# Taps of the first three blocks on TensorE, with other early transfers and signals, in a two-layer recurrence

### What is the reference?

```python
# layer 0: causal convolution with 16 taps, the same for all sequences, then a diagonal recurrence
conv = conv_b + sum(x_pad[:, k:k+L, :] * cond[k] for k in range(16))
proj = conv @ Wp + bp                       # (16, 256, 128)
B_t, C_t = softplus(proj[..., :64]), tanh(proj[..., 64:])
u = x @ Ws + bs
state = decay * state + dt * B_t * u        # over the 256 steps, from 0
x = x + (C_t * state) @ Wo + bo
# layer 1: a recurrence with a full matrix
h = tanh(h @ Wh + x[:, t] @ Wx + b)         # over the 256 steps, from cond
x = x + h                                   # all in float32
```

### What does the change do?

The warm-up matmuls become six with 256 columns instead of eight with 128. Blocks 0, 1 and 2 have all 16 taps on TensorE, so `tap_of_second`, `join_second` and the taps of block 2 on VectorE go; block 1's sum is copied out of PSUM by ScalarE, block 2's by VectorE. The diagonals are made in four parts, by channel half. Early transfers: the second half of block 0's slots is split over two queues, block 2's slots become an `early` pair, x arrives by single blocks for blocks 0 and 1, and `x_now` of block 2 is a copy by GpSimd out of `x_sb`. In the loop the pieces set no semaphores: whoever waited for a piece now waits for a step's matmuls behind it (`mm_ready[0]`). The prologue's `project` and `inputs` of block 0 use weights 64 wide. The last half's sum with h is on VectorE, in two parts (seven steps, then one).

```diff
-GROUPS = [4, 3] + [2] * (BLOCKS - 2)
-EARLY = 2
+GROUPS = [4, 4, 4] + [2] * (BLOCKS - 3)
+EARLY = 3
...
+        def wait_steps(engine, n, s):
+            engine.wait_ge(mm_ready[0], STEPS * n + s + 1)
+
+        def wait_summed(engine, k, n):
+            if n < 3:
+                engine.wait_ge(conv_summed[k], n + 1)
+            else:
+                wait_steps(engine, n - 3, 5 if k else 3)
+
+        def wait_projected(engine, n):
+            if n < 2:
+                engine.wait_ge(z_ready, n + 1)
+            else:
+                wait_steps(engine, n - 2, 13)
+
+        def wait_outputs(engine, n):
+            if n < 1:
+                engine.wait_ge(output_ready, n + 1)
+            else:
+                wait_steps(engine, n - 1, 10)
...
             load_early(0, 0)
-            load_x(0)
+            load_early_half()
+            load_x_early(0)
             load_early(1, 0)
             load_early(1, 1)
-            load_third(0)
-            load_x_block(2, x_in[1])
+            load_early(2, 0)
+            load_x_early(1)
             sp.dma_start(Wxh_sb[:, :, :, :].rearrange("p w k n -> p (w k n)"), Wxh).then_inc(Wxh_in, 16)
-            load_third(1)
+            load_early(2, 1)
             load_slots(3)
-            load_x_now(2)
-            load_x_block(3, x_fourth_in)
+            load_x(1)
...
             carry(0)
+            copy_x_now()
             for n in range(BLOCKS):
                 if n + 1 < BLOCKS:
                     carry(n + 1)
                 add_h(2 * n)
-                add_h(2 * n + 1)
+                if n + 1 < BLOCKS:
+                    add_h(2 * n + 1)
...
             for m in range(2):
                 prefill(m)
+            evacuate(1, 0)
+            evacuate(1, 1)
             absolutes(1)
...
             def conv_early(n, k):
-                pe.wait_ge(early_in[n][k], 16)
-                if n:
-                    pe.wait_ge(conv_ready[k], 16 * n)
-                to = conv_ps[k].rearrange("p j (h n) -> p h j n", n=CHUNK)
-                for g in range(GROUPS[n]):
-                    if n + k == 0 and g % 2 == 0:
-                        pe.wait_ge(diag_ready, g // 2 + 1)
+                pe.wait_ge(early_in[n][k], 16 * (2 if n == 0 and k == 1 else 1))
+                if n == 1:
+                    pe.wait_ge(conv_ready[k], 16)
+                to = conv_ps[k] if n < 2 else rec_ps[1][k][:, 0:COLS].rearrange("p (j n) -> p j n", j=2)
+                to = to.rearrange("p j (h n) -> p h j n", n=CHUNK)
+                for g in range(4):
+                    if n == 0 and g % 2 == 0:
+                        pe.wait_ge(diag_ready, 2 * k + g // 2 + 1)
...
-            for i in range(8):
-                last = nc.tensor.matmul(rec_ps[0][i % 2][:, 0:HCOLS], zeros[:, :], zeros[:, :],
+            for i in range(6):
+                last = nc.tensor.matmul(rec_ps[0][i % 2][:, 0:2 * P].rearrange("p (a n) -> p a n", a=2), zeros[:, :],
+                                        zeros[:, :].unsqueeze(1).broadcast_to([P, 2, P]),
                                         start=True, stop=True, skip_group_check=True)
             last.then_inc(warmed, 1)
...
             conv_early(1, 0)
             conv_early(1, 1)
-            conv_third(0)
+            conv_early(2, 0)
             pe.wait_ge(tail_step, SCANNED_IN)
...
             for i in range(4):
                 drive(0, i, P)
-            conv_third(1)
+            conv_early(2, 1)
...
+            def evacuate_third(k):
+                wait_summed(dve, k, 2)
+                wait_projected(dve, 1)
+                nc.vector.tensor_copy(conv[:, k, :, :], rec_ps[1][k][:, 0:COLS].rearrange("p (j n) -> p j n", j=2)
+                                      ).then_inc(conv_read[k], 16)
+
+            def add_last_half():
+                i = HALVES - 1
+                r = i % OUT_RING
+                dve.wait_ge(stored[r], 16 * (i // OUT_RING))
+                dve.wait_ge(out_ready, i)
+                for first, until in ((0, 7), (7, 8)):
+                    for m in range(2):
+                        dve.wait_ge(h_ready[m], 1 + 8 * i + until)
+                        ins = nc.vector.tensor_tensor(
+                            out_sb[:, r, m, :].rearrange("p (j t b) -> p j t b", j=2, t=8)[:, :, first:until, :],
+                            x1[:, 1, m, :].rearrange("p (j t b) -> p j t b", j=2, t=8)[:, :, first:until, :],
+                            h[:, m, 8 + first:8 + until, :].rearrange("p t (j b) -> p j t b", j=2), ALU.add)
+                ins.then_inc(out_ready, 1)
...
             residual(0, 0)
             residual(0, 1)
-            for i in range(AHEAD):
-                tap(2, i)
+            evacuate_third(0)
+            evacuate_third(1)
```

More of the change, by code:

```diff
@@ L42 @@
 TAPS_AT = (8, 8, 9, 9, 10, 11, 11, 12, 13, 13, 14, 15), (0, 1, 3, 4)
-TAPS_AT_FIRST = (0, 0, 1, 1, 2, 2, 3, 3, 4, 4, 5)
-AHEAD = 5
 def vector_taps(n):
-    if n == 2:
-        return [(8, 0), (9, 0), (10, 0), (11, 0), (8, 1), (12, 0), (9, 1), (13, 0), (10, 1), (14, 0), (11, 1), (15, 0),
-                (12, 1), (13, 1), (14, 1), (15, 1)]
     return [(s, h) for s in range(4 * GROUPS[n], TAPS) for h in range(2)]
@@ L86, in build @@
         early4 = sb("early4", [P, 2, EARLY * CHUNKS, TILES, 2, CHUNK])
-        third4 = sb("third4", [P, 2, TILES, 2, SLOT])
         slots4 = sb("slots4", [P, 2, TILES, 2, SLOT])
@@ L110, in build @@
         params_in, Wps_in, Wo_in, Wxh_in = [sem("in_" + n) for n in ("params", "Wps", "Wo", "Wxh")]
+        x_early_in = [sem(f"x_early_in{n}") for n in range(2)]
         x_in = [sem(f"x_in{n}") for n in range(BLOCKS // 2)]
-        x_fourth_in = sem("x_fourth_in")
         x_now_in = sem("x_now_in")
         early_in = [[sem(f"early_in{n}{k}") for k in range(2)] for n in range(EARLY)]
-        third_in = [sem(f"third_in{k}") for k in range(2)]
         slot_in = sem("slot_in")
@@ L161, in load_early, with load_early_half @@
                              x4_first[n, :, k]).then_inc(early_in[n][k], 16)
-            def load_third(k):
-                sp.dma_start(third4[:, k, :, :, :].rearrange("p c j n -> p (c j n)"), x4[2, :, k]).then_inc(third_in[k], 16)
+            def load_early_half():
+                sp.dma_start(early4[:, 1, 2:CHUNKS, :, :, :].rearrange("p h c j n -> p (h c j n)"),
+                             x4_first[0, :, 1, 2 * TILES * 2 * CHUNK:]).then_inc(early_in[0][1], 16)
             def load_slots(n):
                 if n > 3:
-                    sp.wait_ge(conv_summed[1], n)
+                    wait_summed(sp, 1, n - 1)
                 sp.dma_start(slots4[:, :, :, :, :].rearrange("p k c j n -> p (k c j n)"),
@@ L184, in load_x, with load_x_early @@
                              xp[p].rearrange("p (k j n) -> p k j n", k=2, j=2)).then_inc(x_in[p], 16)
-            def load_x_block(n, landed):
+            def load_x_early(n):
                 sp.dma_start(x_sb[:, :, :, n * JCOLS:(n + 1) * JCOLS],
-                             xb[n].rearrange("p (k j n) -> p k j n", k=2, j=2)).then_inc(landed, 16)
+                             xb[n].rearrange("p (k j n) -> p k j n", k=2, j=2)).then_inc(x_early_in[n], 16)
             def load_x_now(n):
-                if n > 2:
-                    sp.wait_ge(z_ready, n)
+                wait_projected(sp, n - 1)
                 sp.dma_start(x_now[:, :, :, :].rearrange("p k j n -> p (k j n)"), xb[n]).then_inc(x_now_in, 16)
@@ L216, in _ @@
                 if n == 0:
-                    sp.wait_ge(conv_summed[1], 4)
+                    wait_summed(sp, 1, 3)
                     load_quarter(4, 0)
@@ L221, in _ @@
                 if n + 4 == BLOCKS:
-                    sp.wait_ge(conv_summed[1], BLOCKS)
+                    wait_summed(sp, 1, BLOCKS - 1)
                     sp.sem_inc(slot_in, 16 * 3)
@@ L228, in _ @@
                     load_quarter(4, 1)
-                    sp.wait_ge(output_ready, 2)
+                    wait_outputs(sp, 1)
                     load_quarter(4, 2)
@@ L236, in _ @@
                 if n + 3 == BLOCKS:
-                    sp.wait_ge(z_ready, BLOCKS)
+                    wait_projected(sp, BLOCKS - 1)
                     sp.sem_inc(x_now_in, 16 * 2)
@@ L269, in carry, with copy_x_now @@
                 pool.tensor_copy(state[:, :, 0], state[:, :, STEPS]).then_inc(carried, 1)
+            def copy_x_now():
+                pool.wait_ge(x_in[1], 16)
+                pool.tensor_copy(x_now[:, :, :, :], x_sb[:, :, :, 2 * JCOLS:3 * JCOLS]).then_inc(x_now_in, 16)
             carry(0)
+            copy_x_now()
             for n in range(BLOCKS):
@@ L281, in _ @@
             act.dma_start(params[:, :], vec).then_inc(params_in, 16)
-            act.dma_start(early4[:, 1, 0:CHUNKS, :, :, :].rearrange("p h c j n -> p (h c j n)"),
-                          x4_first[0, :, 1]).then_inc(early_in[0][1], 16)
+            act.dma_start(early4[:, 1, 0:2, :, :, :].rearrange("p h c j n -> p (h c j n)"),
```

(82 more changed lines are left out.)

### Where does the old version spend its time?

How to read it: one execution, slowest core, us unless ns; L and a number is a source line. 1 busy time by engine, 2 the same in 40 slices (tenths; PEclk the granted TensorE clock), 3 DMA queues, 4 the chain that set the end, 5 groups by cost and what they waited for, 6 DMA issues and landing times.

```text
span 216.9 us, 24622 instructions
## 1 busy us (share of the span) xinstructions
PE 200.9 (93%) x11272; PEld 168.6 (78%) x11272; DVE 164.0 (76%) x477; ACT 131.9 (61%) x684; POOL 35.6 (16%) x93
## 2 busy tenths in 40 slices
PE   6899664999999999999999999999999999999994
PEld 6667553787888879797979797878888797979793
DVE  1687986689899998998999989898998989152200
ACT  2351632767666676758585857676666767585442
POOL 2000020121212111111211121211121112111111
PEclk9999999999999999999999999999999999999999
DMA  5998124665545736291628472655345011000000
GB/s 181 374 392 332 27 81 122 227 243 192 173 144 175 260 115 224 60 345 65 258 74 297 140 259 81 227 202 178 144 136 204 24 59 39 24 24 26 26 24 24
DMA packets 15157, 33.63 MB, mean 155 GB/s; under 512 B 1440, under 2 KB 10400, under 8 KB 13600
## 3 DMA queue, kind: packets, MB, share of 16 engines
q1 hardware_dynamic: 14544, 32.51, 44.1%
q10 hardware_dynamic: 592, 0.89, 1.2%
HBM read 29.20 MB, written 4.19 MB: 154 GB/s over the span
## 4 chain that ended last, share of the span: by engine, by line
PE 81%; issue 3%; DVE 2%; ACT 1%; POOL 0%; POOLq 0%; DVEq 0%
PE psum L456 38%; PE psum L447 14%; PE psum L404 12%; PE psum L436 7%; PE psum L414 7%; PE psum L425 4%; ACT h L357 1%; DVE conv_acc L703 1%; DVE y L656 0%; POOL out_sb L261 0%; DVE state L648 0%; POOLq L57 0%; DVE conv L703 0%; DVE state L635 0%; DVE z_log L619 0%
## 5 line engine op out<-in xcount | busy, mean ns | idle before, releaser
L456 PEld LDWEIGHTS psum<-h,Wxh_sb 128*32 128x32 f32 x8192 | 114.6, 110 | 35.9 <-ACT h L357 30.6
L456 PE MATMUL psum<-h,Wxh_sb 128*32 128x16 f32 x8192 | 124.1, 186 | 8.3 <-issue 2.8
L357 ACT ACTIVATE h<-psum 128x16 f32<-128x16 f32 x512 | 88.0, 184 | 68.9 <-PE psum L456 57.9
L703 DVE SCALAR_TENSOR_TENSOR conv_acc<-x_sb,params,conv_acc 128x256 f32<-128x256 f32 x168 | 76.6, 507 | 0.2
L447 PE MATMUL psum<-x,Wxh_sb 128*32 128x128 f32 (+1 forms) x1032 | 48.6, 276 | 0.0
L261 POOL TENSOR_TENSOR out_sb<-x,h 128x128 f32<-128x128 f32 x64 | 31.1, 508 | 94.7 <-ACT h L357 94.7
L404 PE MATMUL psum<-slots,diag 128*32 128x256 f32 x512 | 40.6, 383 | 0.0
L671 DVE SCALAR_TENSOR_TENSOR x<-psum,params,x_sb 128x128 f32<-128x128 f32 x64 | 19.4, 344 | 10.9 <-PE psum L436 8.2
L310 ACT ACTIVATE z_sq<-z_exp,shifts 128x128 f32<-128x128 f32 x64 | 24.8, 393 | 0.1
L447 PEld LDWEIGHTS psum<-x,Wxh_sb 128*32 128x32 f32 (+1 forms) x1032 | 24.7, 111 | 0.2 <-issue 0.2
L414 PE MATMUL psum<-conv,Wps_sb 128*32 128x128 f32 (+1 forms) x560 | 22.7, 274 | 0.0
(11 more groups left out here) (52 smaller groups left out, 99.8 us busy)
## 6 DMA issues: line engine op xcount, KB each, us to landing
slots<-in_x SPq DMA_DIRECT2D x12, 1280.0 KB, 5.7
out_dram<-out_sb SPq DMA_DIRECT2D x32, 128.0 KB, 1.7
x_sb<-in_xp SPq DMA_DIRECT2D x7, 512.0 KB, 6.8
x_now<-in_xb SPq DMA_DIRECT2D x14, 256.0 KB, 2.6
early<-in_x_first SPq DMA_DIRECT2D x3, 512.0 KB, 9.3
third<-in_x SPq DMA_DIRECT2D x2, 640.0 KB, 11.8
slots<-in_x SPq DMA_DIRECT2D x4, 320.0 KB, 3.4
early<-in_x_first ACTq DMA_DIRECT2D x1, 512.0 KB, 6.5
```

Source lines behind the costliest of these rows:

```text
L357: nc.scalar.activation(h[:, m, s, :].rearrange("p (j b) -> p j b", j=2), src, ACT.Tanh).then_inc(h_ready[m], 1)
L456: last = nc.tensor.matmul(to[q * Q:(q + 1) * Q], Wh_sb[:, k, at:at + Q], before, start=False, stop=k == 1, skip_group_check=True)
L703: ins = nc.vector.scalar_tensor_tensor(out=(conv if last else conv_acc)[:, k, :, :], in0=x_sb[:, k, :, first:first + JCOLS], scalar=params ...
```

### How long did it take before?

| what | value |
|---|---|
| time before, median of 3 | 218.12 us (217.75 to 218.33) |
| the profiled execution: time, and span of its core | 218.73 us, 216.9 us |
| TensorE matmul (PE) busy | 200.9 us, 93% |
| TensorE weight load (PEld) busy | 168.6 us, 78% |
| VectorE (DVE) busy | 164.0 us, 76% |
| ScalarE (ACT) busy | 131.9 us, 61% |
| GpSimd (POOL) busy | 35.6 us, 16% |
| HBM read, written | 29.20 MB, 4.19 MB |
| share of TensorE in the chain that ended last | 81% |

### Did it help?

Run time stayed within half a per cent, up by 0.42%.

The changed kernel takes 219.75 us (median of 20 executions, 217.94 to 221.81) against 218.60 us (217.75 to 219.75) for the kernel before: ratio 1.0042, 95% interval 1.0022 to 1.0063. The profiled execution took 218.73 us, span 216.9 us, which is the span of before as well: one of the shorter executions of the changed kernel, so the loss in the medians is not in this pair; what the change moved from one stage to another is.

What follows compares the result with a forecast made beforehand. Dependent steps on TensorE and ScalarE fill almost all the span; the change acts at the ends. 0.7 - 1.5 + 0.2 + 0.2 - 0.5 = -0.9 us, and a little for signals: 216.9 us, range 215.5 to 218.4.

Steps and rivals of the forecast that it cites:

- The convolution of block 0 and the warm-ups: Prologue: closer warm-ups, earlier diagonals and the halved transfer give back about 1.7 us of block 0's 4.39 us convolution.
- the reasons that the forecast gave: Prologue, for the 1.7 us: warm-ups reaching up to the first real matmul, earlier diagonals, the halved transfer.
- 0.7 us later: Loop start: 48 more tap instructions cost 2.77 us, about 0.4 falling into the y wait, against 1.7 us given back.
- TensorE's 1.5 us wait for y should go: First block: VectorE no longer runs block 2's taps, so TensorE's wait for y disappears, 1.5 us won.
- 1.5 less 0.2: First block: 1.5 us won from the y wait, of which the waits with no releaser may take back 0.2 us.
- Transfers are let go up to a step later; I add 0.2 us: First block: without the signals of pieces, transfers are released up to a step later, costing 0.2 us.
- the strongest way to a slower end: Block 4's fourth slot quarter late, TensorE waiting 1.5 us in block 1, prologue gain failing: about 219.5 us; slower 0.16.
- the other half of that way: Prologue: its clock gain fails too, costing another 1.5 us.
- A little for signals in the loop: Loop: a small unsized gain from signals, added to the sum of -0.9 us.
- The end: After the last step: the last sum took GpSimd 0.86 us; on VectorE one of eight steps remains, 0.5 us won.

### Why was the prediction wrong?

It forecast 216.9 us; the time is 219.75 us, slower by 0.42% (0.22% to 0.63%). The main cause is one transfer of 320 KB, the last quarter of the slots of block 4. Its release was moved from the last projection of the first block to the step behind it, and the quarter landed when TensorE had waited 1.9 us for it. With the four quarters put into one transfer that is released earlier, and nothing else altered, the wait is gone and the ratio goes from 1.0042 to 0.9948, 2.0 us. With only that quarter issued ahead of the load that waits, the ratio is 0.9949; there the medians of all executions fall by 1.2 us.

- **The convolution of block 0 and the warm-ups: right, a little better than said.** 1.7 us were to come back; the 64 instructions take 2.38 us in place of 4.39, so 2.0 us. The granted clock reads 1.00 in both stretches, so it does not tell what slowed the old one. The kernel before with twenty tiny matmul instructions added behind its warm-ups tells more: they cut the idle time ahead of the 64 instructions from 1.39 to 0.41 us, and these took 2.38 us there as well. So of the reasons that the forecast gave, warm-ups that reach closer to the first real matmul were enough there. With 48 more tap instructions the loop starts at 21.5 us against 21.4; 0.7 us later was forecast.
- **"TensorE's 1.5 us wait for y should go": it went, and was worth little.** This is the first step that failed: it was counted as 1.3 us won (1.5 less 0.2). In the first pass of the loop TensorE halts without a releaser, four times in the kernel before and three times in the changed one.

- **"Transfers are let go up to a step later; I add 0.2 us": it cost 2.0 us.** This is the step that cost most. The danger had been named as the strongest way to a slower end, with about the right wait (1.5 us), and was priced too low; the other half of that way, a prologue that gives nothing back, did not come.

  A step is 0.72 us in the steady blocks; but a boundary of the 16 KB pieces stood 6 matmul instructions into the step that releases the quarter, ahead of the 16 that set its signal. The new prologue has 20 matmul instructions more, and that put it there: in the kernel before it stood 27 in. In three traces with this prologue TensorE halts there: 1.30 us with the quarter issued first and 1.84 us with the signals put back, both at full clock, and 0.99 us with the slots in one transfer, at half clock. In the changed kernel's own trace TensorE came to it at half clock and about a microsecond later than in the kernel before, and no halt is seen; the quarter went out 1.33 us later than before all the same.

  With 14 instructions taken out again the release came before the halt, the wait for slots vanished, and the ratio was 0.9948 (0.9918 to 0.9977), with a prologue shorter by 0.4 us in it. With the late release and 20 tiny instructions put into the kernel before, TensorE halted 2.13 us at that boundary, the same wait of 1.9 us stood behind it, and the ratio was 1.0071.
- **The clock.** After the halt of 2.35 us the changed kernel has a stretch at half the granted clock, 1.2 GHz, which the trace of the kernel before lacks. Windows of the changed kernel (stretch, length, busy us of PE, PEld, DVE, ACT, POOL, granted clock, DMA share, GB/s):

```profile
32.00:34.00 2.00, 0.07 (x4) 0.07 (x8) 2.00 (x6) 0.00 (x0) 0.00 (x0) 0.91 0.69 202
34.00:36.00 2.00, 2.00 (x72) 1.89 (x76) 1.41 (x4) 0.55 (x3) 0.00 (x0) 0.50 0.04 15
36.00:38.00 2.00, 1.99 (x96) 1.69 (x88) 0.00 (x0) 0.56 (x4) 0.00 (x0) 0.74 0.00 0
```

  The quarter is late without it too: with the late release in the kernel before, the clock was full up to 43 us and the wait the same 1.9 us. Nor does it explain the loss by itself: with the slots in one transfer, the executions at a lower mean clock have a median of 217.9 us. What it costs was not separated. Of the changed kernel's 20 executions, 4 show a mean granted clock of 1.000, with a median of 218.4 us, the 16 others one of 219.9 us. With only the quarter issued first, the two groups lie further apart, 216.6 and 219.8 us; why little is won there at the lower clock stays open.
- **"A little for signals in the loop": 0.9 us over the 13 steady blocks.** A steady block takes 11.52 us without the pieces' semaphores and 11.59 with them, in every trace here, with or without the rest of the change; the waits on them changed together with the signals.
- **The end: right.** 0.5 us was forecast, 0.61 us came.

With these sizes the forecast's own sum would read 0.1 for the start, nothing for y, 2.0 for the transfer, 0.9 off for the signals and 0.6 off for the end: 0.5 to 0.6 us slower, where 0.9 was measured. The rest is not assigned to a stage.

What stays open besides is the spread: the changed kernel's executions lie between 217.94 and 221.81 us, the profiled one a microsecond below the median, and no slower execution of it was seen in a trace.

### What carries over to other kernels?

Before a wait in the first pass of a loop is priced, look at what the engine waits for when that wait is gone: the waits without a releaser, their distance in instructions, and the fetches on the instruction queues. A release that is moved "one step back" in the program is one step late only where instructions flow and the clock is the same; count the instructions to the next halt, and move transfers that have no slack by dependence, not by convenience. Here the better kernel is the change itself with the slots in one transfer, issued as soon as their buffer is free: 217.70 us, ratio 0.9948.

### What did the runs show of the hardware?

- In the first pass of this loop, in the traces without a wait for y, TensorE halted for 0.6 to 2.9 us at all but one of the boundaries between pieces of 128 matmul instructions with their weight loads, 4.0 to 6.1 us in sum. Twenty matmul instructions more ahead of the loop moved one boundary from 27 to 6 or 7 instructions into its step, and fourteen fewer moved it from 6 to 20. The page of the changed kernel has the fetches in its list of queues (packets, MB, share):

```profile
q8 instruction: 7, 0.11, 0.2%
```

- Four semaphore signals set by matmuls between the steps, with the waits on them, went with a block of 16 steps that was 0.07 us longer (11.59 against 11.52 us).
- The same 64 matmul instructions took 4.39 us after 1.39 us of idle time on TensorE and 2.38 us after 0.41 us, with the granted clock at 1.00 in both traces.
